# Layer-normed rows kept turned in DRAM, raw rows of 257 in the sum of the exps, and a constant in the last feature: one change to a graph layer on one core

## The chip, the core and the metric

The kernel runs on one NeuronCore of a Trainium2 chip. Its engines are TensorE (PE, the matmuls; PEld are its weight loads), VectorE (DVE), ScalarE (ACT), GpSimd (POOL) and SyncE (SP, which issues DMAs); 16 DMA engines move data between DRAM and SBUF. Each engine takes its own instructions in program order and waits on semaphores. The metric is the device time of one launch in microseconds (us), median of several runs. Before the change it is 3415.76 us (three runs, 3410.22 to 3417.28).

## The reference, cut to what matters

50000 nodes with 256 features, 25000 weighted edges. `xn` is the layer norm of x. Three blocks are computed:

```
xn = layernorm(x)                                   # no gain, no bias
gnn = two graph convolutions of xn (W1, b1, W2, b2), each mixed 0.9 : 0.1 with its input
mix: k = softmax over the NODES of xn @ Wk;  context = k.T @ (xn @ Wv), per head
     out = (xn @ Wq) @ context;  gate = sigmoid(gelu(LN(xn) @ Wg1 + bg1) @ Wg2 + bg2)
     mix = (out * gate) @ Wproj + bproj
x = x + gnn + mix
x = x + ffn(layernorm(x))                           # sign(x @ W) * (|x| @ |W|) and a bias
```

The softmax over nodes is kept as a running maximum and two running sums: the matrix `gsum` = sum over nodes of exp(key) times the row of features, and the sums of the exps themselves.

## The kernel before

The rows are cut into 98 tiles of 512 rows (128 partitions with 4 rows of 256 each); the last tile overlaps the one before. The program is a set-up stage (tiles named `i_`) and four stages that each run over all 98 tiles, with a barrier between two stages. Every engine has its own loop (`walk`), written out by hand as `step(t)` with lookahead (`a.ahead(k)`), so the order on each engine is the order of the calls in `step`; semaphores join the engines. Products that need more precision than float32r are made of three float32r matmuls of high and low parts (`product`, line 204).

Set-up: edge tables, the degrees, and the weights with their parts. Stage **g**: statistics of a tile (DVE), roots by `pow` on POOL, `normalize` on ACT, eight transposes on PE (`turn`), the parts `xTh` (ACT, from PSUM) and `xTl` (DVE, from PSUM, in `rest`), then for each of the four rows `product` into `pPQ` and a matmul of `ones` with `s_parts` (line 725) that adds one constant row, the second convolution's share of the first bias. ACT (`scaled`) and DVE (`first_step`) drain `pPQ` into `qs` and `h1`, and SP stores both.

Stage **k** reads x again, normalizes and turns it again, makes the same parts, stores both parts to DRAM (`xth_d`, `xtl_d`) for stage m, and x plus a hundredth of `xn` (`base`, the tensor `xb`) as the start of the node sums. Its PE step is `keys` (12 float32r matmuls into `pK`), the transposes of the next tile, `exp_sums` of the tile before (float32, `xn` against the turned exps `en`), `edge_sums`, and `exp_rows` (eight transposes of the exps). DVE takes the running maximum, ACT the exps with an accumulator for their sums, which DVE adds to `esum`. POOL gathers messages (`k_xg`), and scatters the summed messages of a tile with an add in DRAM; a scatter waits until the scatter before has landed.

Stage **m** reads the two parts back and computes hidden layer, gate, output, projection and the second step's messages; `alike` makes the equality matrix of the edges, and four small DVE operations turn it into the scatter's rows `rowi`. Around PE's `pGt` runs a ring of dependences: `gate` (ACT tanh), `gated` (DVE), `yTh` (ACT), `rest_of_gated` (DVE, `yTl`), then on DVE `coefs`, `join`, `scale_hidden`, then gelu and `hid_s` on ACT, `rest_of_hidden` on DVE, and `pGt` of the next tile. Stage **f** is the last block; the change doesn't touch it.

Of the kernel before, what the change touches and what calls it, by code (L numbers as in the profile page):

```python
# [34 lines left out]
INFO = 8  # L35
# [65 lines left out]
def build_gps(nc, x, src, dst, edge_weight, W1, b1, W2, b2, Wqkv, Wproj, bproj, ln_g, ln_b,  # L101
# [7 lines left out]
    with ExitStack() as ctx:  # L109
# [33 lines left out]
        xth_d, xtl_d = dram("xth_d", (TILES, P, 2 * TILE)), dram("xtl_d", (TILES, P, 2 * TILE))  # L143
# [11 lines left out]
        s_parts, c_parts, e_parts = (sb(n, [P, 2, D], f32r) for n in ("s_parts", "c_parts", "e_parts"))  # L155
# [62 lines left out]
        with ExitStack() as s0:  # L218
# [32 lines left out]
            rows_ready, abs_ready, eps_added, split_r = sem("rows_ready"), sem("abs_ready"), sem("eps_added"), sem("split_r")  # L251
# [3 lines left out]
            N_LOADS = 19  # L255

            @block.sync
            def _(sp):
# [17 lines left out]
                for tile, v in ((b1_row, b1), (b2_row, b2), (bproj_row, bproj), (ffnb_row, ffn_b)):  # L276
                    sp.dma_start(tile[:, :], v.rearrange("(a n) -> a n", a=1).partition_broadcast(P)).then_inc(loaded, 16)
# [55 lines left out]
            def _(dve):  # L333
# [3 lines left out]
                ch = Chain(dve, dve_steps, 29, 0)  # L337
# [104 lines left out]
                dve.wait_ge(split_r, 1)  # L442
                pairs = ((wpq[:, :, :], wpq_s), (wqkv[:, :, D:2 * D], wk_s), (wproj[:, :, :], wproj_s), (wg1g[:, :, :], wg1g_s))
# [4 lines left out]
                dve.wait_ge(split_r, 2)  # L448
# [19 lines left out]
                for n, parts in enumerate((s_parts, c_parts, e_parts)):  # L468
# [4 lines left out]
            def _(pe):  # L473
# [16 lines left out]
                pe.wait_ge(loaded, 16 * N_LOADS)  # L490
                for area, w in ((pT[:, 0, :], w1), (pT[:, 1, :], wqkv), (pK[:, 0, :], wffn)):
# [28 lines left out]
        with ExitStack() as s1:  # L520
# [5 lines left out]
            r2, r2T = sb1("r2", [P, TILES, ROWS]), sb1("r2T", [TILES, TILE])  # L526
            xTh, xTl = ring1("xTh", 2, [P, 2, TILE], f32r), ring1("xTl", 2, [P, 2, TILE], f32r)
# [4 lines left out]
            x_in = sems("x_in", 4)  # L532
# [3 lines left out]
            xT_p, hi_r, lo_r, pq_p, q_r, h_r, hcol_r = (  # L536
                sem("xT_p"), sem("hi_r"), sem("lo_r"), sem("pq_p"), sem("q_r"), sem("h_r"), sem("hcol_r"))
# [4 lines left out]
            def _(sp):  # L542
# [26 lines left out]
                for b in range(2):  # L569
                    sp.wait_ge(rows_out[b], 32 * (TILES // 2))  # L570
                sp.wait_ge(r2_out, 16)

            @block.gpsimd
            def _(pool):
# [54 lines left out]
                pool.memset(esum[:, :], 0.0)  # L629
                for b in range(2):  # L630
# [1055 lines left out]
```

## Time and profile before

| | us |
|---|---|
| median of three runs | 3415.76 |
| the profiled execution | 3416.07 |
| its span, first to last instruction | 3414.3 |
| PE busy | 3203.7 (94%) |
| DVE busy | 2698.1 (79%) |
| ACT busy | 2144.2 (63%) |
| POOL busy | 2075.2 (61%) |

The span is 1.8 us shorter than the execution. Busy times overlap on an engine where one instruction starts before the one ahead has ended. The set-up ends at about 193 us, stage g at 895, k at 1765, m at 2768; f ends the program. The granted TensorE clock is 0.98 of full speed over the span. A stage's time per tile is read from the distance between two starts of the same instruction of two neighbouring tiles.

### The profile page before, as it was taken

How to read it: one execution, taken by the hardware profiler on the slowest of the kernel's cores; microseconds unless marked ns; L12 is line 12 of the kernel's file. 1: busy time of each engine (PE TensorE's matmuls, PEld its weight loads, DVE VectorE, ACT ScalarE, POOL GpSimd, SP SyncE). 2: the span in 40 equal slices, each digit the busy share in tenths (PEclk: the TensorE clock that was granted, in tenths of full speed). 3: DMA queues.
4: the chain of work that ended last, by engine and by line, in shares of the span. 5: the costliest groups of instructions: out<-in, count | busy, mean ns of one | idle time of the engine just before them, and what ended most of it. 6: DMA issues, size and time to landing. Idle time of an engine off the chain costs nothing. (4 is left out here: it accounts for less than half of the span.)

```text
span 3414.3 us, 68947 instructions
## 1 busy us (share of the span) xinstructions
PE 3203.7 (94%) x17506; PEld 2717.1 (80%) x17506; DVE 2698.1 (79%) x7635; ACT 2144.2 (63%) x4025; POOL 2075.2 (61%) x2383
## 2 busy tenths in 40 slices
PE   7879999999799999999989999999999969999998
PEld 4558888888688888888878888888888857777777
DVE  8967777777588888888857777777777769999997
ACT  0047777666588888888855555555555547777776
POOL 0046666666566676666645656666665647777776
PEclk9989999999899999999999999999999989999999
DMA  1046666666699999999979999999999957777775
GB/s 45 4 159 231 225 233 230 226 224 229 235 318 318 314 314 320 316 317 314 316 232 322 305 306 309 303 308 305 305 310 304 294 189 245 250 246 250 248 248 183
DMA packets 326632, 883.45 MB, mean 259 GB/s; under 512 B 47676, under 2 KB 125309, under 8 KB 326583
## 3 DMA queue, kind: packets, MB, share of 16 engines
q1 hardware_dynamic: 245047, 778.35, 65.9%
q0 software_dynamic: 81536, 104.53, 15.0%
q8 instruction: 20, 0.33, 0.0%
q14 instruction: 29, 0.24, 0.0%
HBM read 467.86 MB, written 414.85 MB: 259 GB/s over the span
## 5 line engine op out<-in xcount | busy, mean ns | idle before, releaser
L1224 POOL DMA_INDIRECT agg_d<-m_comb,m_rowi x196 | 330.9, 1688 | 324.7 <-ACT m_comb L1441 118.4
L877 POOL DMA_INDIRECT h_d<-k_comb,k_rowi x196 | 339.6, 1733 | 220.6 <-ACT k_comb L1105 177.9
L1526 POOL TENSOR_TENSOR f_x2b<-f_x,ffnb_row 128x256 f32<-128x256 f32 x392 | 357.2, 940 | 134.6 <-issue 72.1
L1624 PE MATMUL f_pA<-wabsT,f_absx 128*128 128x256 f32 x1568 | 370.9, 379 | 0.0
L582 POOL TENSOR_TENSOR g_roots<-g_ve,minus_half 128x8 f32<-128x8 f32 x98 | 164.1, 1675 | 322.6 <-DVE g_ve L657 313.1
L1008 PE MATMUL k_pG<-k_xn,k_en 128*128 128x256 f32 x1568 | 354.8, 379 | 1.4 <-ACT k_en L1099 1.4
L1624 PEld LDWEIGHTS f_pA<-wabsT,f_absx 128*128 128x128 f32 x1568 | 298.0, 190 | 41.9
L1008 PEld LDWEIGHTS k_pG<-k_xn,k_en 128*128 128x128 f32 x1568 | 290.3, 190 | 37.1 <-ACT k_en L1099 1.6
L763 ACT ACTIVATE g_qs<-g_pPQ,g_dv 128x256 f32<-128x256 f32 x392 | 185.6, 473 | 211.6 <-PE g_pPQ L725 153.2
L204 PE MATMUL g_pPQ<-wpq_hi,g_xTh 128*128 128x512 f32 x784 | 317.3, 405 | 0.0
L204 PE MATMUL g_pPQ<-wpq_lo,g_xTh 128*128 128x512 f32 x784 | 311.1, 397 | 0.0
L204 PE MATMUL g_pPQ<-wpq_hi,g_xTl 128*128 128x512 f32 x784 | 309.7, 395 | 0.0
L686 DVE SCALAR_TENSOR_TENSOR g_h<-g_qs,g_dv,g_pPQ 128x256 f32<-128x256 f32 x392 | 182.4, 479 | 126.6 <-ACT g_qs L763 125.8
L745 ACT ACTIVATE g_xn<-g_xt,g_roots 128x256 f32<-128x256 f32 x392 | 232.4, 594 | 38.7 <-DVE g_r L670 38.7
L858 POOL DMA_INDIRECT k_xg<-q_d,k_info x196 | 217.9, 1112 | 59.6 <-issue 59.3
L1212 POOL DMA_INDIRECT m_xg<-h_d,m_info x196 | 210.2, 1073 | 60.0 <-issue 60.0
L616 POOL DMA_INDIRECT g_dvd<-dinv_d,g_info x196 | 195.0, 995 | 66.6 <-issue 64.2
L204 PE MATMUL m_pZ<-wproj_hi,m_yTl 128*128 128x256 f32 x784 | 221.3, 282 | 0.0
L204 PE MATMUL m_pZ<-wproj_lo,m_yTh 128*128 128x256 f32 x784 | 220.5, 281 | 0.0
L1056 ACT ACTIVATE k_xn<-k_xt,k_roots 128x256 f32<-128x256 f32 x392 | 212.6, 596 | 11.8 <-DMA k_drow<-drow_d 11.8
L204 PE MATMUL m_pZ<-wproj_hi,m_yTh 128*128 128x256 f32 x784 | 220.0, 281 | 0.0
L1641 ACT ACTIVATE f_xf<-f_x,f_nmr,f_rstd 128x256 f32<-128x256 f32 x392 | 203.2, 600 | 22.5 <-DVE f_nmr L1571 22.5
(271 smaller groups left out, 9575.5 us busy)
## 6 DMA issues: line engine op xcount, KB each, us to landing
h_d<-g_h SPq DMA_DIRECT2D x98, 528.0 KB
m_h<-h_d SPq DMA_DIRECT2D x98, 528.0 KB, 4.8
g_xt<-in_x SPq DMA_DIRECT2D x98, 512.0 KB, 5.3
q_d<-g_qs SPq DMA_DIRECT2D x98, 512.0 KB
k_xt<-in_x SPq DMA_DIRECT2D x98, 512.0 KB, 6.2
xth_d<-k_xTh SPq DMA_DIRECT2D x98, 512.0 KB, 3.8
xtl_d<-k_xTl SPq DMA_DIRECT2D x98, 512.0 KB, 4.7
agg_d<-k_xb SPq DMA_DIRECT2D x98, 512.0 KB, 6.3
```

What stands on the lines that cost most here:

```text
L204: last = te.matmul(result, left(k, l), right(k, r), start=start and k == 0 and n == 0, stop=stop and k == 1 and n == len(PASSES) - 1)
L616: pool.indirect_dma_start(dvd[a.u][:, c:c + 1], None, dinv_d[:, :], where).then_inc(dvd_in, 16)
L745: done = a_.activation(xn[a.b][:, r, :], xt[a.u][:, r, :], ACT.Identity, bias=roots[a.u][:, 2 * ROWS + r:2 * ROWS + r + 1], scale=roots[a. ...
L858: pool.indirect_dma_start(xg[a.u][:, c, :], None, q_d[:, :], where).then_inc(g_in[a.u], 16)
L877: pool.indirect_dma_start(h1_d[:, :], where, comb[a.b][:, c, :], None, compute_op=ALU.add).then_inc(scattered, 16)
L1008: last = te.matmul(pG[:, c, :], en[a.b][:, r, c * P:(c + 1) * P], xn[a.u][:, r, :], start=r == 0, stop=r == ROWS - 1)
L1056: last = a_.activation(xn[a.u][:, r, :], xt[a.u][:, r, :], ACT.Identity, bias=roots[a.u][:, 2 * ROWS + r:2 * ROWS + r + 1], scale=roots[a. ...
L1212: pool.indirect_dma_start(xg[a.u][:, c, :], None, h1_d[:, :], where).then_inc(g_in[a.u], 16)
L1224: pool.indirect_dma_start(agg2_d[:, :], where, comb[a.b][:, c, :], None, compute_op=ALU.add).then_inc(scattered, 16)
L1526: last = pool.tensor_tensor(x2b[a.b][:, r, :], x2[a.u][:, r, :], ffnb_row[:, :], ALU.add)
L1624: last = te.matmul(halves(pA)[:, r, :], absx[a.b][:, k, r * P:(r + 1) * P], wabsT[:, k, :], start=False, stop=r % 2 == 1 and k == 1)
L1641: last = a_.activation(xf[a.b][:, r, :], x2[a.u][:, r, :], ACT.Identity, bias=nmr[a.u][:, r:r + 1], scale=rstd[a.u][:, r:r + 1])
```

## The change

Five things are changed together.

- **A constant in the last feature.** A layer-normed row sums to zero, so its last feature is minus the sum of the others. The set-up subtracts the last row of each weight from the other rows; stage g writes only 255 features of `xn` and keeps 1.0 in the last column, and the constant row is added into the last row of `wpq`. The matmul with `s_parts` goes. Six more broadcasts are loaded in the set-up.
- **The turned tile is stored once.** In stage g ACT copies the transposes from PSUM to `xTf` (float32, four buffers), SP stores it to `xT_d`, and DVE makes both parts from SBUF (a cast and a subtraction). Stage k loads `xTf` and makes the parts again (ACT, DVE); so does stage m (one ACT copy, one DVE subtraction a tile). `xth_d` and `xtl_d` go.
- **No normalizing and no transposes in stage k.** `base` works on raw x with the scale and shift of each row: two rows on ACT, two on DVE.
- **Rows of 257.** `exp_sums` multiplies raw x, of 256 columns and one more that holds the row's divisor (`std_all`, kept in stage g, copied by POOL), with exps scaled by each row's root (`take_exps`, now four operations). Column 257 of `gsum` is then the sum of the exps; `accum_out`, `rsum` and `esum` go. The mean is taken off once, at the start of stage m. x is loaded into rows of 257 elements, and this load now waits for `exp_sums` of the tile that had the buffer.
- **The scatter's rows are kept.** Stage k writes them into `info_all`; stage m copies them on POOL (`of_rows`) and drops the accumulators and the four DVE operations.

```diff
-        xth_d, xtl_d = dram("xth_d", (TILES, P, 2 * TILE)), dram("xtl_d", (TILES, P, 2 * TILE))
+        xT_d = dram("xT_d", (TILES, P, 2 * TILE))
...
+                v.scalar_tensor_tensor(wpq[:, 1, 0:D], s_row[:, :], ident[:, P - 1:P], wpq[:, 1, 0:D], ALU.mult, ALU.add).then_inc(split_r, 1)
...
+                    v.tensor_copy(of_pair(std_all, a.t), ve[a.u][:, 0:ROWS])
...
-                    for c in range(2):
-                        dve.wait_ge(hi_r, 2 * a.t + c + 1)
-                        last = v.tensor_tensor(xTl[a.b][:, c, :], pT[:, c, :], xTh[a.b][:, c, :].bitcast(f32), ALU.subtract)
-                    last.then_inc(lo_r, 1)
+                    dve.wait_ge(xT_r, 2 * (a.t + 1))
+                    after(dve, pq_p, ROWS * (a.t - 1))
+                    v.tensor_copy(xTh[a.b][:, :, :], xTf[a.u][:, :, :]).then_inc(hi_r, 1)
+                    dve.wait_ge(hi_r, a.t + 1)
+                    v.tensor_tensor(xTl[a.b][:, :, :], xTf[a.u][:, :, :], xTh[a.b][:, :, :].bitcast(f32), ALU.subtract).then_inc(lo_r, 1)
...
-                        product(te, pPQ[:, r, :], rows_of(parts, r), whole(wpq_s), True, False)
-                        te.matmul(pPQ[:, r, 0:D], ones[:, :], s_parts[:, 0, :], start=False, stop=True).then_inc(pq_p, 1)
-
+                        product(te, pPQ[:, r, :], rows_of(parts, r), whole(wpq_s), True, True).then_inc(pq_p, 1)
+
+                pe.wait_ge(zeroed, 1)
...
+                        after(sp, xb0_r, a.t - 3)
+                        after(sp, xb1_r, a.t - 3)
+                        after(sp, g_p, a.t - 3)
+                        sp.dma_start(xt[a.u][:, :, 0:D], tile_rows(x, a.t).rearrange("p (r w) -> p r w", r=ROWS)).then_inc(x_in[a.u], 16)
...
+                    pool.tensor_copy(xt[a.u][:, :, D], of_pair(std_all, a.t)).then_inc(roots_r, 1)
...
-                            last = te.matmul(pG[:, c, :], en[a.b][:, r, c * P:(c + 1) * P], xn[a.u][:, r, :],
+                            last = te.matmul(pG[:, c, 0:D + 1], en[a.b][:, r, c * P:(c + 1) * P], xt[a.u][:, r, :],
...
-                    transposes(a.ahead(1))
                     exp_sums(a.ahead(-1))
...
-                        a_.activation(fresh[0], fresh[1], ACT.Exp, bias=negmax[a.b][:, c:c + 1], accum_out=rsum[a.b][:, c:c + 1])
+                        a_.activation(eT[:, c, :], pK[:, c, :], ACT.Exp, bias=negmax[a.b][:, c:c + 1])
...
+                    rest(a.ahead(1))
                     rest_of_gated(a)
...
+                    first_parts(a.ahead(1))
                     act.wait_ge(gate_p, a.t + 1)
```

**Stage g, DVE, one step** (`g_qs`, `g_pPQ`: the drained products; `g_roots`, `g_r`: the roots of a later tile). Before:

```order
L648 BN_STATS g_stat<-g_xt 128x6 x4
L652 BN_AGGR g_mv<-g_stat 128x2 x4
L656 TENSOR_SCALAR g_ve<-g_mv 128x4
L657 TENSOR_SCALAR g_ve<-g_mv 128x4
L677 TENSOR_TENSOR g_xTl<-g_pT,g_xTh 128x512 x2
L684 COPY g_h<-g_dv 128x4
L686 SCALAR_TENSOR_TENSOR g_h<-g_qs,g_dv,g_pPQ 128x256 x3
```

Now, the same piece:

```order
L675 BN_STATS g_stat<-g_xt 128x6 x4
L679 BN_AGGR g_mv<-g_stat 128x2 x4
L683 TENSOR_SCALAR g_ve<-g_mv 128x4
L684 TENSOR_SCALAR g_ve<-g_mv 128x4
L705 CAST g_xTh<-g_xTf 128x1024
L707 TENSOR_TENSOR g_xTl<-g_xTf,g_xTh 128x1024
L713 COPY g_h<-g_dv 128x4
L715 SCALAR_TENSOR_TENSOR g_h<-g_qs,g_dv,g_pPQ 128x256 x3
```

The two subtractions that read PSUM have become a cast and one subtraction that read SBUF alone, in the same place of the step.

**Stage k, PE, the middle of a step** (from the last matmul of the keys to the first of the edge sums). Before:

```order
L204 MATMUL k_pK<-k_xTh,wk_hi 128x512
L204 MATMUL k_pK<-k_xTl,wk_hi 128x512
L204 MATMUL k_pK<-k_xTh,wk_lo 128x512
L198 MATMUL k_pT<-ident,k_xn 128x128 x8
L1008 MATMUL k_pG<-k_xn,k_en 128x256 x8
L1019 MATMUL k_pC<-k_msg_hi,k_same 128x256
```

Now:

```order
L207 MATMUL k_pK<-k_xTh,wk_hi 128x512
L207 MATMUL k_pK<-k_xTl,wk_hi 128x512
L207 MATMUL k_pK<-k_xTh,wk_lo 128x512
L1045 MATMUL k_pG<-k_xt,k_en 128x257 x8
L1056 MATMUL k_pC<-k_msg_hi,k_same 128x256
```

The eight transposes have left, and the sums of the exps follow the keys at once.

**Stage m, DVE, one step** (`m_zb`: `join`; `m_yT`, `m_yTl`: `gated` and its rest). Before:

```order
L1266 SCALAR_TENSOR_TENSOR m_same,m_cnt<-m_drow,m_info,tri 128x128
L1268 TENSOR_TENSOR m_rowf<-spare,m_info 128x2
L1271 SCALAR_TENSOR_TENSOR m_rowf<-m_cnt,m_rowf 128x2
L1273 TENSOR_TENSOR m_rowf<-m_rowf,m_info 128x2
L1277 CAST m_rowi<-m_rowf 128x2
L1297 TENSOR_TENSOR m_hid_s<-m_hid,m_hid_s 64x512
L1284 SCALAR_TENSOR_TENSOR m_msg_lo<-m_xg,m_c,m_msg_hi 128x256 x2
L1318 SCALAR_TENSOR_TENSOR m_zb<-m_h,m_dd,m_pZ 128x256 x2
L1303 SCALAR_TENSOR_TENSOR m_yT<-m_gT,m_pO 128x1024
L1307 TENSOR_TENSOR m_yTl<-m_yT,m_yTh 128x1024
```

Now:

```order
L1295 SCALAR_TENSOR_TENSOR m_same<-m_drow,m_info,tri 128x128
L1323 TENSOR_TENSOR m_hid_s<-m_hid,m_hid_s 64x512
L1304 SCALAR_TENSOR_TENSOR m_msg_lo<-m_xg,m_c,m_msg_hi 128x256 x2
L1344 SCALAR_TENSOR_TENSOR m_zb<-m_h,m_dd,m_pZ 128x256 x2
L1329 SCALAR_TENSOR_TENSOR m_yT<-m_gT,m_pO 128x1024
L1312 TENSOR_TENSOR m_xTl<-m_xTf,m_xTh 128x1024
L1333 TENSOR_TENSOR m_yTl<-m_yT,m_yTh 128x1024
```

The four small operations are gone from behind the equality matrix, and the subtraction for the next tile stands between `m_yT` and `m_yTl`.

## Rows read from the trace of the kernel before

**Rows 1.** Windows, stages g, k, m; columns stand in the answer's first line.

```profile
core 0: us, PE busy (x) PEld busy (x) DVE busy (x) ACT busy (x) POOL busy (x), PEclk, DMA share, GB/s
193.00:895.00 702.00, 685.56 (x3532) 576.06 (x3532) 520.52 (x1946) 475.14 (x981) 424.11 (x701) 0.99 0.62 220
895.00:1765.00 870.00, 858.67 (x4897) 759.31 (x4898) 697.17 (x2054) 692.95 (x1569) 589.37 (x581) 0.99 1.01 311
1765.00:2768.00 1003.00, 932.41 (x5317) 803.41 (x5315) 741.35 (x1874) 501.29 (x785) 596.12 (x588) 0.99 0.97 297
```

**Rows 2.** Timeline, stage g, PE: start us, duration us, instruction.

```profile
501.29 0.28 PE L725 MATMUL g_pPQ<-s_parts,ones 128*128 128x256 f32 x1
501.41 1.03 PE L198 MATMUL g_pT<-ident,g_xn 128*128 128x128 f32 x8
...
508.34 1.03 PE L198 MATMUL g_pT<-ident,g_xn 128*128 128x128 f32 x8
```

**Rows 3.** Waits, stage g, DVE: us in total, times, longest us.

```profile
DVE g_h L686 <- ACT g_qs L763: 125.8, 227, 1.9
```

**Rows 4.** Timeline, stage g, DVE, inside the same tile.

```profile
504.75 1.28 DVE L677 TENSOR_TENSOR g_xTl<-g_pT,g_xTh 128x512 fp32r<-128x512 f32 x2
505.95 0.16 DVE L684 COPY g_h<-g_dv 128x4 f32<-128x4 f32 x1
```

**Rows 5.** Groups by form, DVE, a cast of this shape: busy us, mean ns, idle.

```profile
L446 DVE CAST wpq_hi<-i_wpq 128x1024 fp32r<-128x1024 f32 x1 | 0.7, 685 | 0.0
```

**Rows 6.** Timeline, stage g, POOL, the roots of a tile.

```profile
505.12 1.68 POOL L582 TENSOR_TENSOR g_roots<-g_ve,minus_half 128x8 f32<-128x8 f32 x1 [2.16 <-DVE g_ve L657]
```

**Rows 7.** Timeline, start of stage g, PE and POOL.

```profile
196.30 1.97 PE L198 MATMUL g_pT<-ident,g_xn 128*128 128x128 f32 x8 [22.78 <-ACT g_xn L745]
...
198.65 1.89 POOL L631 MEMSET g_h<- 128x1056 f32 x2
```

**Rows 8.** Timeline, stage k, PE, middle of a step.

```profile
1301.83 1.03 PE L198 MATMUL k_pT<-ident,k_xn 128*128 128x128 f32 x8
1302.70 3.62 PE L1008 MATMUL k_pG<-k_xn,k_en 128*128 128x256 f32 x16
```

**Rows 9.** Timeline, stage k, POOL's scatters and the ACT copy they wait for.

```profile
1299.87 1.93 POOL L877 DMA_INDIRECT h_d<-k_comb,k_rowi  x1 [1.72 <-ACT k_comb L1105]
1302.11 1.59 POOL L877 DMA_INDIRECT h_d<-k_comb,k_rowi  x1 [0.30 <-issue]
...
1307.16 0.60 ACT L1105 ACTIVATE k_comb<-k_pC 128x512 f32<-128x512 f32 x1 [0.89 <-PE k_pC L1020]
...
1308.60 1.93 POOL L877 DMA_INDIRECT h_d<-k_comb,k_rowi  x1 [1.72 <-ACT k_comb L1105]
```

**Rows 10.** Line L877: what POOL waited for (us, times), and landing of its DMAs.

```profile
  ACT k_comb L1105: 177.9, 92
...
DMA to landing us min/median/max: 3.8/5.5/6.7
```

**Rows 11.** Timeline, stage m, DVE and ACT around the gate.

```profile
2300.27 1.22 DVE L1303 SCALAR_TENSOR_TENSOR m_yT<-m_gT,m_pO 128x1024 f32<-128x1024 f32 x1 [0.96 <-issue]
2302.70 1.22 DVE L1307 TENSOR_TENSOR m_yTl<-m_yT,m_yTh 128x1024 fp32r<-128x1024 f32 x1 [1.21 <-ACT m_yTh L1458]
...
2310.18 1.22 DVE L1303 SCALAR_TENSOR_TENSOR m_yT<-m_gT,m_pO 128x1024 f32<-128x1024 f32 x1 [0.95 <-issue]
...
2301.60 1.06 ACT L1458 ACTIVATE m_yTh<-m_yT 128x1024 fp32r<-128x1024 f32 x1 [1.43 <-DVE m_yT L1303]
...
2308.82 1.27 ACT L1454 ACTIVATE m_gT<-m_pGt,bg2c 128x512 f32<-128x512 f32 x2 [1.29 <-PE m_pGt L1398]
```

**Rows 12.** Timeline, stage m, POOL's gathers of a tile.

```profile
2301.84 1.02 POOL L1212 DMA_INDIRECT m_xg<-h_d,m_info  x1 [0.30 <-issue]
2303.16 1.61 POOL L1212 DMA_INDIRECT m_xg<-h_d,m_info  x1 [0.30 <-issue]
```

**Rows 13.** Timeline, stage f, POOL and DVE at the same time.

```profile
3002.57 3.67 POOL L1526 TENSOR_TENSOR f_x2b<-f_x,ffnb_row 128x256 f32<-128x256 f32 x4 [1.39 <-DVE f_res L1580]
...
3005.73 0.54 DVE L1565 TENSOR_SCALAR f_ve<-f_mv 128x4 f32<-128x4 f32 x1 [0.15 <-DVE f_mv L1561]
```

More of the change, by code:

```diff
@@ L467, in _ @@
                 ch.end()
-                for n, parts in enumerate((s_parts, c_parts, e_parts)):
+                for n, parts in enumerate((c_parts, e_parts)):
                     for r in range(2):
@@ L570, in _ @@
                     sp.wait_ge(rows_out[b], 32 * (TILES // 2))
+                for u in range(4):
+                    sp.wait_ge(xT_out[u], 16 * ((TILES + 3 - u) // 4))
                 sp.wait_ge(r2_out, 16)
@@ L883, in step @@
                     of_edges(a.ahead(4))
-                for u in range(3):
-                    of_roots(At(0, u))
                 for u in range(4):
@@ L893, in _ @@
                     gathers(At(0, u))
+                pool.wait_ge(st_r, 1)
+                for u in range(3):
+                    of_roots(At(0, u))
                 walk(pool, step)
@@ L943, in rest @@
                         return
-                    for c in range(2):
-                        dve.wait_ge(hi_r, 2 * a.t + c + 1)
-                        last = v.tensor_tensor(xTl[a.b][:, c, :], pT[:, c, :], xTh[a.b][:, c, :].bitcast(f32), ALU.subtract)
-                    last.then_inc(lo_r, 1)
+                    dve.wait_ge(hi_r, a.t + 1)
+                    v.tensor_tensor(xTl[a.b][:, :, :], xTf[a.u][:, :, :], xTh[a.b][:, :, :].bitcast(f32), ALU.subtract).then_inc(lo_r, 1)
                 def rest_of_messages(a):
@@ L1063, in first_parts @@
                         return
+                    act.wait_ge(x_in[a.u], 48 * (a.i + 1))
                     after(act, k_p, a.t - 1)
-                    after(act, tile_out[a.b], 48 * a.uses())
-                    for c in range(2):
-                        act.wait_ge(xT_p, 2 * a.t + c + 1)
-                        a_.activation(xTh[a.b][:, c, :], pT[:, c, :], ACT.Copy).then_inc(hi_r, 1)
+                    a_.activation(xTh[a.b][:, :, :], xTf[a.u][:, :, :], ACT.Copy).then_inc(hi_r, 1)
                 def first_of_messages(a):
@@ L1096, in take_exps @@
                     after(act, g_p, a.t - 1)
-                    for r in range(0, ROWS, 2):
-                        scale = tailmask[:, 0:1] if a.fixed() and a.t == TILES - 1 else 1.0
-                        last = a_.activation(en[a.b][:, r:r + 2, :], pE[:, r // 2, :].rearrange("p (r n) -> p r n", r=2), ACT.Copy, scale=scale)
+                    for r in range(ROWS):
+                        factor = last_rstd if a.fixed() and a.t == TILES - 1 else roots[a.u]
+                        last = a_.activation(en[a.b][:, r, :], pE[:, r // 2, (r % 2) * D:(r % 2 + 1) * D], ACT.Copy, scale=factor[:, r:r + 1])
                     last.then_inc(en_r, 1)
@@ L1436, in first_of_messages, with first_parts @@
                     last.then_inc(mhi_r, 1)
+                def first_parts(a):
+                    if not a.live():
+                        return
+                    act.wait_ge(xT_in[a.u], 48 * (a.i + 1))
+                    after(act, o_p, a.t - 1)
+                    a_.activation(xTh[a.b][:, :, :], xTf[a.u][:, :, :], ACT.Copy).then_inc(hi_r, 1)
                 def take_sums(a):
```

245 lines of the change are left out of this document (132 added, 113 removed).

## The prediction, made before the result was known

> **What bounds the kernel now.** I read the windows of the three stages first. In stage g PE is busy for 685.56 of 702 us, in k for 858.67 of 870, in m for 932.41 of 1003; the next engine, DVE, for 520.52, 697.17 and 741.35 [rows 1]. The reader is to see two kinds of stage. In g and k PE is the limit: on its timeline instruction follows instruction. Between two starts of the transposes in g lie 508.34 - 501.41 = 6.93 us a tile [rows 2], and between two scatters of neighbouring tiles in k 1308.60 - 1299.87 = 8.73 [rows 9]. DVE in g waits for PE's products by way of ACT: 125.8 us in all, 1.28 a tile [rows 3]. In m PE has gaps, 70 us in the stage, and a ring of dependences sets the period: `gated` to `gated` is 2310.18 - 2300.27 = 9.91 us [rows 11], and its steps follow each other within 0.1 us: tanh ends at 2308.82 + 1.27 = 2310.09, `gated` starts at 2310.18; a tile earlier `gated` ends at 2301.49, `yTh` runs from 2301.60 to 2302.66, `yTl` starts at 2302.70. The second thing that can set a stage is the memory system: the DMA engines are busy for 1.01 and 0.97 of the time in k and m, for 0.62 in g [rows 1].
>
> All terms are made against the profiled execution, 3416.07 us, of which 3414.3 are the span; the median of three runs, 3415.76, differs from it by 0.3, which I neglect. A measurement of this kernel can tell about 0.2%, 7 us, from no change.
>
> **Stage g: -41 us.** Removed: four matmuls of the constant row. Each takes 0.28 us by itself, but the next instruction starts 501.41 - 501.29 = 0.12 later [rows 2], so PE gains 4 x 0.12 = 0.48 a tile and would run at 6.45. The question is DVE. It is occupied for 6.93 - 1.28 = 5.65 a tile. The two subtractions out of PSUM took 505.95 - 504.75 = 1.20 to the next instruction's start [rows 4]. In their place come a cast of 128x1024, 0.685 [rows 5], of which I count 0.60, since neighbouring instructions overlap by some 0.08 here (504.75 + 1.28 = 506.03 against 505.95 [rows 4]); the wait for that cast, 0.15 by the nearest row of DVE waiting for its own work [rows 13]; and a subtraction of 128x1024, 1.22 by `yTl` of the same form [rows 11], 1.14 after the same overlap. A small copy of the divisors is added, 0.07 of start-to-start time (I take half of the 0.16 of [rows 4]). That is +0.60 + 0.15 + 1.14 + 0.07 - 1.20 = +0.76, and DVE comes to 6.41: level with PE's 6.45. Two engines that are level, with semaphores between them, run a little slower than either: I take 6.50, -0.43 x 98 = -42, rounded to -41. The bounds are -46 (PE alone, 6.45 and some of the ramp) and -25 (DVE at 6.67). ACT's copy of the turned tile has the work of the copy that made `xTh`. SP issues one store of 512 KB a tile more, which at the stage's 220 GB/s and a share of 0.62 leaves the DMA engines at about 0.62 x (220 + 75)/220 = 0.83 at the old period and 0.9 at the new: hidden.
>
> **The same, by a rule.** The row first: POOL's root of a tile runs from 505.12 to 506.80 [rows 6], and DVE's copy at 505.95 took 0.16 inside it [rows 4], so these two did not stop each other. In stage f, however, a DVE instruction on four columns took 0.54 and ended at 3006.27, 0.03 after POOL's additions had ended at 3006.24 [rows 13]: there DVE seems to have stood behind POOL. The Trainium skill, "SBUF — State Buffer", section "Who interferes with whom", says that DVE with two inputs in SBUF shares a read port with GpSimd's reads, and that the one that comes second waits for the other's whole instruction. The old subtraction had one input in PSUM, the new one has both in SBUF, so the page speaks against this part of the change. By it the subtraction would wait for the root and the stage would get slower; without it the sum above holds. This is a rival below, priced from rows.
>
> **Stage k: -70 us.** The eight transposes leave: 1302.70 - 1301.83 = 0.87 a tile [rows 8], -85 us if nothing else comes up. The 16 matmuls get a 257th column each, 1/256 of their 3.62 [rows 8], +0.01. PE would run at 7.87. ACT and DVE get lighter: on ACT the four rows of `normalize` become two rows of `base`, the accumulators' readings go; on DVE one `base` of 128x1024 becomes two of 128x256, and the second subtraction reads SBUF, as in m, 1.22. ACT's two copies of the turned exps become four of half the size. Both engines were busy for 692.95 and 697.17 of 870 us, 7.1 a tile [rows 1], less than PE's new 7.87, and stay under it. What can be late next is POOL. A scatter waits until that of the tile before has landed. From a tile's first scatter to its second are 1302.11 - 1299.87 = 2.24 [rows 9]; from issue to landing 3.8, 5.5 or 6.7 (shortest, median, longest) [rows 10]; and POOL's restart I take as the 0.84 between the end of ACT's copy (1307.76) and the scatter (1308.60) [rows 9]. So the chain closes in 2.24 + 3.8 + 0.84 = 6.9 at the shortest and 8.6 at the median. Today it is seldom the last: 92 of the waits at this line are for ACT's copy, 177.9 us [rows 10], 1.9 each. For the median speaks that POOL's instructions stretch beside new two-input subtractions (a gather 1.61 instead of 1.02 beside `yTl` [rows 12, 11]). For a shorter landing speaks the traffic: a tile moved 311 GB/s x 8.88 us = 2.76 MB [rows 1], and 1 MB of stored parts becomes 0.5 MB of loaded `xTf`, so the scatter's packets queue behind less. I take a landing of 4.9, between shortest and median: 8.0, -0.72 x 98 = -70. Bounds: -84 (PE alone) and -15 (8.58). The new waits of x's load for `exp_sums` of the tile that had the buffer queue SP's next load and store behind them, but the load is issued more than a step before its first reader, against a landing of 6.7 at the most: hidden.
>
> **Stage m: +3 us.** DVE gets a subtraction of 1.14, placed before `yTl`, where DVE waits 1.21 for ACT's `yTh` [rows 11]. ACT gets a copy of 128x1024, 1.06 by `yTh`, placed before tanh, where ACT waits 1.29 [rows 11]. Both fit, with 0.07 and 0.23 to spare; with nothing to spare in DVE's case I count 0.03 a tile, +3, and bounds of 0 and +10. Four small DVE operations go, off the ring in front of `join`, and POOL copies eight bytes a partition more. PE's loads and waits change from DMA to DVE's semaphore, a step earlier: nothing. A tile moves 0.5 MB less.
>
> **The ends: +5 us.** PE's first transposes now wait until POOL has zeroed; they started at 196.30, and the last of those memsets ended at 198.65 + 1.89 = 200.54 [rows 7]: +4. Six broadcasts and five more subtractions in the set-up, +1; the mean taken off at the start of m, two reductions and two small steps, +2.4 (1.23 us each with overlap would be the most, by `gated`'s 1.22 for 1024 elements [rows 11]); no normalizing and turning before k's first keys, -2.5. Bounds 0 and +12.
>
> Sum: -41 - 70 + 3 + 5 = -103, 3416 - 103 = **about 3312 us**.
>
> **The rivals.** (B) The scatters hold k. If landing stays at its median, or POOL's busier port eats what the traffic gives, the period is 8.5: -22 instead of -70, 3360. For it: a share of 1.01 of the DMA engines [rows 1]. Against it: ACT's copy comes last 92 times [rows 10]. (C) Slower: POOL's root stops DVE in g. If the subtraction comes 0.3 after the root has begun, it waits 1.4 of the root's 1.68 [rows 6]; DVE at 6.41 + 1.4 = 7.81 a tile against 6.93, +86 instead of -41, **3439**. It decides from a wait of 0.52 a tile on, where DVE comes to 6.93. The Trainium skill, "SBUF — State Buffer", section "Who interferes with whom", would have it so. The 0.16 inside the root [rows 4] speaks against it, and the root can shift to a place where DVE waits anyway. (D) In m the subtraction does not fit, as ACT's `yTh` ends before it is done: at worst 1.14 x 98 = 112 on the ring, 3312 - 3 + 112 = 3421, no change. (E) A moving row at a pitch of 257 elements is read at half the pace: the 16 matmuls took 3.62 [rows 8], so +355 at most, 3667; nothing in the trace shows such a pitch. (G) The ring of m is not the limit but DMA is, and with 0.5 MB less the stage falls to PE's own 932.41/98 = 9.51 a tile against 9.91 [rows 1, 11]: -39 instead of +3, 3270.
>
> **How the numbers follow.** Forecast 0.56, own range 3285 to 3350 (from -46 - 84 to -25 - 50, with the ends); B 0.22; G 0.08; C 0.08; D 0.04; E 0.02. Faster: 0.56 + 0.22 + 0.08 = 0.86; same: D, 0.04; slower: C and E, 0.10. The range from 3275 to 3385 holds the forecast and B with its bounds (k at -15 and g at -25 give 3383), and leaves out C, D, E and most of G, 0.2.
>
> **What would show it.** In g: transposes 6.45 to 6.55 apart, no matmul of `s_parts`, DVE's wait for `g_qs` nearly gone. A subtraction far longer than 1.22 and ending with the root is C. In k: keys followed at once by `k_pG` and its 16 matmuls in 3.3 us (7 is E); scatters 8.0 apart, some of them released by a landing; most of them by a landing at 8.5 is B. In m: `m_yTl` still within 0.1 of `yTh`'s end (D if later), and `gated` 9.9 apart (G if 9.5). The forecast is wrong above all if the landing time moves otherwise than the traffic.

## The result, and the profile after

The changed kernel takes 3744.01 us (median) against 3414.66 for the kernel before: a ratio of 1.0965, 95% interval 1.0943 to 1.0986. The forecast was 3312, the range 3275 to 3385, so the sign and the size were both missed. The profiled execution has a span of 3747.3 us, 333.0 more than the 3414.3 of before. Split at PE's first and last instruction of each stage, by the timelines of both kernels:

| stretch | before, us | after, us | difference | forecast |
|---|---|---|---|---|
| start to PE's first transposes of g | 196.3 | 199.5 | +3.2 | ends, +5 in all |
| stage g | 689.8 | 769.9 | +80.1 | -41 |
| end of g to start of k | 14.6 | 23.4 | +8.8 | in the ends |
| stage k | 865.2 | 840.4 | -24.8 | -70 |
| end of k to start of m | 9.2 | 13.4 | +4.2 | in the ends |
| stage m | 989.7 | 1250.9 | +261.2 | +3 |
| the rest (f is the same) | | | +0.3 | 0 |

The windows of the three stages of the changed kernel, with the columns of [rows 1]:

```profile
199.50:969.40 769.90, 666.18 (x3140) 537.12 (x3140) 604.52 (x2015) 458.41 (x976) 496.79 (x679) 0.96 0.76 265
992.80:1833.20 840.40, 794.90 (x4116) 682.40 (x4116) 632.77 (x1948) 603.41 (x1274) 615.71 (x675) 0.98 0.91 258
1846.60:3097.50 1250.90, 1030.50 (x5312) 876.31 (x5312) 806.32 (x1375) 602.59 (x883) 628.92 (x682) 0.90 0.72 197
```

PE was busy for 98% of g and 99% of k before [rows 1]; now it is busy for 87%, 95% and, in m, 82%. It has less to do in g and k and yet waits, and in m its granted clock falls from 0.99 to 0.90 as well. The DMA engines are less busy than before in k and m, and busier in g, 0.76 against 0.62.

**Stage m.** The timelines of DVE, ACT and PE around one gating, which answer to [rows 11]:

```profile
2709.79 1.27 ACT L1494 ACTIVATE m_gT<-m_pGt,bg2c 128x512 f32<-128x512 f32 x2 [0.90 <-PE m_pGt L1430]
...
2711.15 1.22 DVE L1329 SCALAR_TENSOR_TENSOR m_yT<-m_gT,m_pO 128x1024 f32<-128x1024 f32 x1 [1.40 <-issue]
2712.29 1.22 DVE L1312 TENSOR_TENSOR m_xTl<-m_xTf,m_xTh 128x1024 fp32r<-128x1024 f32 x1
2713.57 1.23 DVE L1333 TENSOR_TENSOR m_yTl<-m_yT,m_yTh 128x1024 fp32r<-128x1024 f32 x1
...
2702.05 0.50 PE L207 MATMUL m_pH<-m_xTh,wg1g_hi 128*128 128x512 f32 x1 [2.17 <-DVE m_xTl L1312]
2713.56 0.52 PE L207 MATMUL m_pH<-m_xTh,wg1g_hi 128*128 128x512 f32 x1 [2.17 <-DVE m_xTl L1312]
```

The new subtraction (L1312) fits between `gated` and `yTl` just as forecast, and `yTl` is not late. But the next tile's first product on PE starts 0.05 us after the subtraction's end and has waited 2.17 us for it. Before, PE's step of the next tile needed only loads from DRAM and ran on while ACT and DVE were at tanh and the gating. Now it needs `m_xTl`, which DVE makes behind the gating, which waits for tanh, which waits for the last product of PE's own step. So the whole of PE's step has become part of the ring. The waits of PE in the stage say it in one line (us in total, times, longest):

```profile
PE m_pH L207 <- DVE m_xTl L1312: 215.5, 98, 4.3
```

**Stage g.** What POOL waited for and who waited for its gathers (line L643; L616 before), with the time from issue to landing, first after, then before:

```profile
L643 POOL DMA_INDIRECT g_dvd<-dinv_d,g_info x196: 942/1042/1658, 208.3 to 970.9; - x196
...
  POOL info_all L636: 142.3, 91
...
DMA to landing us min/median/max: 2.3/5.4/6.9
```

```profile
L616 POOL DMA_INDIRECT g_dvd<-dinv_d,g_info x196: 940/973/1221, 204.9 to 882.9; - x196
...
  POOL info_all L609: 65.8, 41
...
DMA to landing us min/median/max: 2.3/2.6/5.7
```

POOL gathers the degrees of a tile's edges and multiplies them one tile later. The median landing of these small gathers has gone from 2.6 to 5.4 us, and 91 of 98 multiplications wait for it. On POOL's and ACT's timelines one tile looks like this:

```profile
569.27 0.59 POOL L621 COPY g_dv<-dv_all 128x4 f32 x1
569.94 1.18 POOL L614 COPY st_all<-g_roots 128x12 f32 x1
571.30 1.68 POOL L609 TENSOR_TENSOR g_roots<-g_ve,minus_half 128x8 f32<-128x8 f32 x1 [0.17 <-issue]
574.50 0.20 POOL L636 TENSOR_TENSOR info_all<-g_info,g_dvd 128x2 f32 x1 [1.52 <-DMA g_dvd<-dinv_d,g_info]
575.32 1.04 POOL L643 DMA_INDIRECT g_dvd<-dinv_d,g_info  x1 [0.62 <-issue]
...
577.78 0.48 POOL L621 COPY g_dv<-dv_all 128x4 f32 x1
...
578.38 0.47 ACT L793 ACTIVATE g_qs<-g_pPQ,g_dv 128x256 f32<-128x256 f32 x1 [3.27 <-POOL g_dv L621]
```

Behind the multiplication at 574.50 stand the next gathers and then the copy of `g_dv` at 577.78, for which ACT has waited 3.27 us. The root at 571.30 waits no longer for DVE, as it did in [rows 6], where POOL had 2.16 us to spare. POOL's own loop is now the longest: two gathers, the landing of the second, the multiplication, and the gathers of the next tile. The copies and the root lie inside the landing and leave 1.52 us of waiting in this tile.

**Stage k.** PE's sums of the exps, POOL's scatters of three tiles, and one ACT copy of the summed messages, for [rows 8, 9]:

```profile
1667.00 3.64 PE L1045 MATMUL k_pG<-k_xt,k_en 128*128 128x257 f32 x16
...
1656.99 1.78 POOL L913 DMA_INDIRECT h_d<-k_comb,k_rowi  x1 [0.78 <-ACT k_comb L1131]
1659.07 1.59 POOL L913 DMA_INDIRECT h_d<-k_comb,k_rowi  x1 [0.31 <-issue]
...
1665.59 1.84 POOL L913 DMA_INDIRECT h_d<-k_comb,k_rowi  x1 [0.81 <-ACT k_comb L1131]
...
1674.62 1.83 POOL L913 DMA_INDIRECT h_d<-k_comb,k_rowi  x1 [2.22 <-DMA h_d<-k_comb,k_rowi]
...
1664.67 0.60 ACT L1131 ACTIVATE k_comb<-k_pC 128x512 f32<-128x512 f32 x1 [1.28 <-DMA h_d<-k_comb,k_rowi]
```

The 16 matmuls of 257 columns take 3.64 us where those of 256 took 3.62 [rows 8]: a pitch of 257 costs nothing. From scatter to scatter are 8.60 and 9.03 us. The profile names ACT's copy for the scatters at 1656.99 and 1665.59, but that copy belongs to the next tile (the one at 1664.67 waits for the same landing as the scatter at 1665.59). Counted by tiles, from tile 20 to tile 89, a scatter starts 8.56 us (median) after its own tile's copy has ended and 0.94 after the scatter before it has landed; in the kernel before it started 0.85 after its own copy. So the landing holds the scatters now. On PE 57 of 97 tiles take 7.9 us, as PE would have it, 12 take 8 to 9 and 28 take 9 to 10.9; the mean over the stage is 8.51.

### The profile page after: what moved, and what is told of

Read it like the earlier page. It is cut to its first block and busy times, and to the rows that moved or that the text cites. A ratio compares the mean times of both kernels' runs of the same rounds, so it can differ in the third digit from the quotient of the medians.

```text
span 3747.3 us, 66507 instructions
## 1 busy us (share of the span) xinstructions
PE 3217.5 (86%) x16330; PEld 2673.2 (71%) x16330; DVE 2798.0 (75%) x7153; ACT 2143.6 (57%) x3829; POOL 2227.6 (59%) x2580
## 5 line engine op out<-in xcount | busy, mean ns | idle before, releaser
L913 POOL DMA_INDIRECT h_d<-k_comb,k_rowi x196 | 320.7, 1636 | 166.8 <-ACT k_comb L1131 57.1
L1045 PE MATMUL k_pG<-k_xt,k_en 128*128 128x257 f32 x1568 | 359.1, 381 | 5.9 <-ACT k_en L1125 5.5
L1045 PEld LDWEIGHTS k_pG<-k_xt,k_en 128*128 128x128 f32 x1568 | 294.8, 189 | 60.0 <-ACT k_en L1125 10.9
L1344 DVE SCALAR_TENSOR_TENSOR m_zb<-m_h,m_dd,m_pZ 128x256 f32<-128x256 f32 x392 | 169.8, 473 | 191.1 <-PE m_pZ L207 191.1
L1236 POOL DMA_INDIRECT m_xg<-h_d,m_info x196 | 267.3, 1364 | 60.1 <-issue 33.0
L207 PE MATMUL m_pH<-m_xTh,wg1g_hi 128*128 128x512 f32 x196 | 96.2, 491 | 215.5 <-DVE m_xTl L1312 215.5
L890 POOL DMA_INDIRECT k_xg<-q_d,k_info x196 | 233.9, 1193 | 59.4 <-issue 59.1
L643 POOL DMA_INDIRECT g_dvd<-dinv_d,g_info x196 | 207.8, 1060 | 93.2 <-issue 87.1
L774 ACT ACTIVATE g_xn<-g_xt,g_roots 128x255 f32<-128x255 f32 x392 | 232.1, 593 | 26.0 <-DVE g_r L698 26.0
L201 PE MATMUL g_pT<-ident,g_xn 128*128 128x128 f32 x784 | 112.8, 290 | 130.0 <-ACT g_xn L774 103.5
L1329 DVE SCALAR_TENSOR_TENSOR m_yT<-m_gT,m_pO 128x1024 f32<-128x1024 f32 x98 | 119.6, 1221 | 137.6 <-issue 135.2
```

The source lines that it names most:

```text
L207: last = te.matmul(result, left(k, l), right(k, r), start=start and k == 0 and n == 0, stop=stop and k == 1 and n == len(PASSES) - 1)
L643: pool.indirect_dma_start(dvd[a.u][:, c:c + 1], None, dinv_d[:, :], where).then_inc(dvd_in, 16)
L774: done = a_.activation(xn[a.b][:, r, 0:D - 1], xt[a.u][:, r, 0:D - 1], ACT.Identity, bias=roots[a.u][:, 2 * ROWS + r:2 * ROWS + r + 1], sc ...
L890: pool.indirect_dma_start(xg[a.u][:, c, :], None, q_d[:, :], where).then_inc(g_in[a.u], 16)
L913: pool.indirect_dma_start(h1_d[:, :], where, comb[a.b][:, c, :], None, compute_op=ALU.add).then_inc(scattered, 16)
L1045: last = te.matmul(pG[:, c, 0:D + 1], en[a.b][:, r, c * P:(c + 1) * P], xt[a.u][:, r, :], start=r == 0, stop=r == ROWS - 1)
```

## The experiments

All tile periods below are the mean distance between the starts of the same PE instruction in neighbouring tiles over a stage (in the changed kernel 7.85 in g, 8.51 in k, 12.56 in m).

**One line moved in m.**

```diff
                     rest_of_messages(a.ahead(1))
+                    rest(a.ahead(1))
                     join(a.ahead(-1), 0)
                     gated(a)
-                    rest(a.ahead(1))
                     rest_of_gated(a)
```

> The changed kernel with one line moved: in stage m DVE makes the low part of the next tile before it joins and gates, not after. Theory (order): PE's first product of a tile waits for this subtraction, which stands behind tanh and the gating of the tile before, so PE's whole step was pulled into the ring; moved ahead, m goes from 12.56 us a tile back to about 9.9 to 10.2, and the kernel to 3480 to 3510. Rival (port): the subtraction with two inputs in SBUF and POOL stop each other, and the added copies load ACT and DVE; the work is the same, so m stays above 12 and the kernel above 3690.

3491.34 us; m at 10.00 a tile, g and k as they were (7.83, 8.50). DVE and PE, from the timeline and the waits of the stage:

```profile
2300.76 1.22 DVE L1312 TENSOR_TENSOR m_xTl<-m_xTf,m_xTh 128x1024 fp32r<-128x1024 f32 x1
2301.89 0.86 DVE L1344 SCALAR_TENSOR_TENSOR m_zb<-m_h,m_dd,m_pZ 128x256 f32<-128x256 f32 x2
2302.68 1.21 DVE L1329 SCALAR_TENSOR_TENSOR m_yT<-m_gT,m_pO 128x1024 f32<-128x1024 f32 x1
2305.10 1.23 DVE L1333 TENSOR_TENSOR m_yTl<-m_yT,m_yTh 128x1024 fp32r<-128x1024 f32 x1 [1.21 <-ACT m_yTh L1498]
...
PE m_pGt L1429 <- DVE m_hid_s L1323: 61.1, 96, 0.7
PE m_pH L207 <- DVE m_xTl L1312: 2.0, 1, 2.0
```

The same subtraction, 1.22 us long, now ends before the gating, and PE waits for it once instead of 98 times. What is left of PE's waits is the old one of the ring, 0.64 a tile. So 253 us of the loss were the place of one line (some 100 of them by way of the clock, as a later run shows). That POOL and the subtraction stop each other can't be much of it, since the subtraction and POOL's work are the same.

**Distance on POOL in g.** Two semaphores for the gathers instead of one, and:

```diff
                     tile_roots(a.ahead(3))
-                    coefs(a.ahead(-1))
+                    coefs(a.ahead(-2))
                     gathers(a)
```

> The changed kernel, but in stage g POOL multiplies a tile's edge degrees two tiles after their gathers, not one. Theory (landing): POOL's loop in g is closed by the landing of its own gathers, which the added store of 512 KB a tile makes later; with a tile more of distance g falls from 7.85 us a tile to 6.5 to 6.9, the kernel to 3610 to 3655. Rival (port): DVE's cast and subtraction on SBUF hold POOL's copies and root up; g stays above 7.5 and the kernel above 3700.

3603.28 us; g at 6.48 a tile, k and m as they were (8.52, 12.56). POOL waits for DVE again, as before the change, and no longer for its own gathers:

```profile
POOL g_roots L609 <- DVE g_ve L685: 125.5, 89, 1.5
```

This is all that kept g from the forecast: 6.48 against the 6.50 of the prediction. The gathers still take 4.5 us (median) to land, at a DMA share of 0.92, but POOL waits for them only once. The gap between g and k closes too (834.9 to 851.2, 16.3 us instead of 23.4).

**The subtraction of g out of PSUM again.**

```diff
-  v.tensor_tensor(xTl, xTf, xTh, ALU.subtract)
+  v.tensor_tensor(xTl, pT, xTh, ALU.subtract)      # and PE's next transposes wait for it
```

> The changed kernel, but in stage g the subtraction reads the turned tile from PSUM, so that one of its two inputs is in SBUF, as before the change; the store of the turned tile stays. Rival (port): POOL's copy of 1.18 us and DVE's waits beside it go, g falls from 7.85 us a tile to about 7.0, the kernel to about 3660. Theory (landing): the traffic is the same, g stays at 7.5 to 7.9, the kernel at 3710 to 3745.

3727.61 us; g at 7.71 a tile. Groups by line on POOL, from 250 to 850 us (count, busy us, mean ns), first of this kernel, then of the changed kernel:

```profile
L621 POOL COPY g_dv<-dv_all 128x4 f32 x78 | 21.4, 274 | 0.3
...
L614 POOL COPY st_all<-g_roots 128x12 f32 x78 | 14.8, 190 | 0.0
```

```profile
L621 POOL COPY g_dv<-dv_all 128x4 f32 x76 | 44.8, 590 | 0.4
L614 POOL COPY st_all<-g_roots 128x12 f32 x76 | 34.2, 450 | 0.0
```

POOL and DVE do stop each other, in the other direction than the rival had it: with two inputs in SBUF it was POOL's copies that stretched, by 0.3 us each on average (1.18 once, above), and not DVE's subtraction, which takes 1.22 in both. That is worth 0.14 us a tile of the 0.8 to 1.4 that g lost. With POOL's distance, in the run before this one, the same subtraction leaves the two copies at 0.21 and 0.19. POOL's wait for the landing is the main cause.

**A quarter of the turned tile.** Both the store and the loads of `xT_d` move `[:, 0:256]` of 1024 columns from the fifth tile on.

> The changed kernel, but from the fifth tile on only a quarter of each turned tile is stored in g and loaded in k and m; the rest of the buffer keeps the data of an earlier tile. That takes 384 KB a tile out of each of the three stages and leaves the instructions of all engines. If the landing of POOL's gathers and scatters behind that traffic sets g and k: g from 7.85 to 6.6 to 7.0 a tile, k from 8.51 to 7.9, m unchanged at 12.5, the kernel at 3580 to 3640. If ports or the order of instructions set them: above 3700.

3614.85 us; g at 7.20 (6.6 to 7.0 was expected), k at 7.86, m at 12.56 a tile. In g POOL's wait for the landing from 250 to 850 us halves, and in k the engines that waited for landings hardly do:

```profile
POOL info_all L637 <- DMA g_dvd<-dinv_d,g_info: 58.3, 51, 2.2
...
POOL h_d L915 <- DMA h_d<-k_comb,k_rowi: 4.4, 1, 4.4
```

(In the changed kernel these two waits are 108.2 and 54.9 us.) So in k 384 KB a tile less beside POOL's scatters is enough to bring them in time: 7.86 a tile is PE's own time. In m, where the order holds PE, 384 KB a tile change nothing.

In g the bytes are worth 0.65 us a tile and are only a part: with three quarters of the added store gone the gathers still land in 4.6 us (median; 5.4 in the changed kernel, 2.6 before). The moment of issue counts as much. In the kernel before, SP's last transfer of a tile and POOL's next gather lie 3.4 us apart in this tile:

```profile
503.74 0.35 SPq L546 DMA_DIRECT2D g_xt<-in_x  x1
507.14 1.04 POOL L616 DMA_INDIRECT g_dvd<-dinv_d,g_info  x1 [0.17 <-issue]
```

Of its 156 gathers in the middle of the stage, the 96 issued 3 us or more after SP's last transfer landed in 2.5 us (median), the 54 issued within 1 us in 4.9. In the changed kernel 126 of 156 go out within 1 us (575.32, above, is 0.09 behind SP's load of x), in this run 131. What moved POOL's gathers to that moment was not tested.

**Work for PE in its wait.**

```diff
+  after(pe, hpre_r, a.t)                             # was behind the next wait
+  for n in range(8):
+      te.matmul(pH, wM_s[0][:, 0, 0:P], wM_s[0], start=True, stop=True)   # nobody reads it
   pe.wait_ge(lo_r, a.t + 1)
```

> The changed kernel, but in m PE multiplies eight times 512 columns that nobody reads, into the bank that the next product overwrites, while it waits for the low part of the next tile (about 1.9 of the 2.17 us of the wait). In the changed kernel two of three tiles take 13.05 us and one 11.51, and in the long ones the granted clock falls to 0.50 for some 3 us behind the wait. If the fall follows from PE's idle time, all tiles come to 11.5 us and the kernel to 3640 to 3660, though PE has more work. If it doesn't, m stays at 12.5 or gets longer by the work that sticks out, and the kernel is at 3740 or above.

3641.93 us: with some 1.9 us of useless matmuls in each of 98 tiles the kernel is 102 us faster, and every tile of m but the first takes 11.51. The clock explains it. First the changed kernel, two neighbouring tiles and then single microseconds of the long one; then a window of this kernel (columns as in [rows 1]; PEclk is the third from the end):

```profile
2700.00:2711.00 11.00, 8.95 (x53) 7.89 (x53) 7.81 (x14) 6.08 (x9) 5.91 (x8) 1.00 0.77 209
2711.00:2724.00 13.00, 10.83 (x56) 9.16 (x55) 8.25 (x14) 6.08 (x10) 6.37 (x8) 0.87 0.75 207
...
2712.00:2713.00 1.00, 0.00 (x0) 0.00 (x0) 1.00 (x2) 0.52 (x1) 0.70 (x2) 1.00 1.04 170
2713.00:2714.00 1.00, 0.44 (x2) 0.39 (x3) 0.94 (x2) 0.54 (x1) 1.00 (x1) 0.96 0.97 115
2714.00:2715.00 1.00, 1.00 (x4) 0.81 (x3) 1.00 (x3) 0.07 (x1) 0.70 (x2) 0.50 0.16 23
2715.00:2716.00 1.00, 1.00 (x3) 0.73 (x3) 0.68 (x2) 0.84 (x2) 1.00 (x4) 0.50 0.53 135
2716.00:2717.00 1.00, 1.00 (x4) 0.79 (x3) 0.75 (x2) 0.02 (x1) 0.12 (x2) 0.50 0.69 152
2717.00:2718.00 1.00, 1.00 (x5) 0.79 (x4) 0.60 (x2) 0.97 (x2) 0.00 (x0) 0.83 0.88 97
```

```profile
2700.00:2800.00 100.00, 97.39 (x547) 82.68 (x546) 69.97 (x122) 53.49 (x79) 54.73 (x59) 1.00 0.80 224
```

PE stands still from about 2711.4 to 2713.6; by the windows, the granted clock is 0.50 from about 2713.9 to 2717.3, the lower level of 1.2 GHz, and the tile takes 13.06 instead of 11.51 (`gated` at 2711.15 and again at 2724.21). This happens in two of three tiles, in a steady pattern. So of the 2.65 us a tile that m lost (12.56 - 9.91), about 1.05 (12.56 - 11.51) are the clock that the wait cost, and 1.6 the longer ring itself.

**The same distance on POOL in the kernel before.**

> The kernel before, with POOL's multiplication of the edge degrees in g two tiles after their gathers, and nothing else changed. Before the change POOL waits in g for DVE's variances and only in a third of the tiles for the landing. If the landing was already there and hidden, little is won: g from 7.03 to 6.93 us a tile, the kernel at 3400 to 3410. If the distance of one tile was harmless before, 3414.

3408.41 us, a ratio of 0.999, interval 0.9979 to 1.0000: g at 6.99 instead of 7.03 a tile, hardly to be told from no change. The distance of one tile was all but harmless while the gathers landed in 2.6 us.

**Both orders mended.**

> The changed kernel with both orders mended: in m the low part of the next tile is made ahead of the join and the gating, in g POOL multiplies the edge degrees two tiles after their gathers. If the two losses are independent they add: 3744 - 253 - 141 = 3350, with g at 6.48 us a tile, k at 8.5 and m at 10.0, and faster than the kernel before by 1.6 to 2.2%. If the gain in g is given back (k or m start with a fuller memory queue), above 3390.

3349.49 us against 3413.16, a ratio of 0.9814 (0.9797 to 0.9830). Its stages g, k and m:

```profile
198.20:834.60 636.40, 633.30 (x3140) 522.00 (x3140) 575.80 (x2015) 473.00 (x977) 439.97 (x683) 0.99 0.91 320
851.10:1680.70 829.60, 792.76 (x4116) 680.30 (x4116) 633.10 (x1948) 602.57 (x1274) 611.72 (x675) 0.99 0.92 261
1693.50:2693.00 999.50, 929.17 (x5312) 792.23 (x5312) 782.86 (x1375) 592.17 (x883) 602.19 (x682) 0.99 0.87 246
```

The two losses add up (3744 - 253 - 141 = 3350), g is bound by PE again (633.30 of 636.40), and this version beats both kernels. Against the kernel before it gains 53 us in g and 36 in k, and gives 10 back in m.

**Five runs on what is left in k**, all on top of both orders, where k takes 8.40 a tile. The six kernels above that share this stage k take 8.40 to 8.52, so a difference of 0.12 a tile, or 12 us, can't be told from no change.

More buffers for the summed messages (`comb` four instead of two):

> The kernel with both orders mended and, in k, four buffers for the summed messages instead of two, so that ACT's copy of a tile's sums no longer waits for the scatter two tiles back. Theory (chain): a scatter still waits for the landing of the one before, 8.5 us from start to start on average, so k stays at 8.4 to 8.5 a tile and the kernel at 3340 to 3355. Rival (buffers): ACT's wait for the landing is what makes PE late; k falls to 7.9 and the kernel to about 3295.

3353.65 us, k at 8.49: no gain. ACT's copy hardly waits for the landing now (5.7 us in all), and a scatter still starts 0.95 us (median) after the landing of the one before. So that copy is not what makes PE late; the scatters are, each waiting for the one before. Behind them POOL gathers the messages of a later tile, and for these ACT waits, 89.5 us in 40 tiles of k with both orders.

The part of the title undone: accumulators, x in rows of 256, no divisors.

```diff
-  a_.activation(eT[:, c, :], pK[:, c, :], ACT.Exp, bias=...)
+  a_.activation(eT[:, c, :], pK[:, c, :], ACT.Exp, bias=..., accum_out=rsum[:, c:c + 1])
-  te.matmul(pG[:, c, 0:D + 1], en, xt[:, r, :], ...)       # xt of 257 columns
+  te.matmul(pG[:, c, 0:D], en, xt[:, r, :], ...)           # xt of 256, and DVE adds up esum
```

> The kernel with both orders mended, and the part of the title undone: in k the exps are summed by ACT's accumulators and DVE again, x lies in rows of 256, its load is one piece of 4 KB a partition, and POOL copies no divisors; everything else of the change stays. ACT gets two accumulator readings of 0.2 us a tile and DVE two sums of 0.2 back, beside PE. Theory (memory queue): pieces of 1 KB instead of 4 KB hold the DMA engines longer, the scatters land later, and with 4 KB pieces k falls from 8.40 to 8.0 to 8.2 us a tile, the kernel from 3349 to 3315 to 3335. Rival (bytes alone): k stays at 8.4 to 8.5, the kernel at 3345 to 3360.

3355.20 us, k at 8.55, and a ratio to the kernel before of 0.9830 (0.9814 to 0.9847), whose interval overlaps that of the 257th column (0.9797 to 0.9830): the theory fell. Rows of 257 instead of accumulators change no more here than the same stage varies between kernels.

Rows without a gap, the 257th column kept (it reads the next row's first feature, so this run leaves the sums of the exps out):

> The kernel with both orders mended; the exps are still summed by a 257th column, but x lies in rows of 256 without a gap and is loaded in one piece of 4 KB a partition, so that the 257th column of a row is the first feature of the next one (the sums of the exps are therefore another quantity). No accumulators come back. It tells the load's pieces and the pitch of 257 from the accumulators: theory (memory queue): k at 8.0 to 8.2, the kernel at 3315 to 3335, as with the accumulators; rival: k at 8.4 to 8.5, no change from 3349.

3339.61 us, k at 8.33. The load of x lands sooner (median 4.4 us instead of 5.4), but the stage gains 0.07 a tile, less than the variation above, and the medians differ by 10 us. Pieces of 1 KB instead of 4 KB are not what holds the scatters up. This too went against the theory.

The load two tiles ahead, and the load of the turned tile three microseconds later:

```diff
-  load_tile(a.ahead(3))
+  load_tile(a.ahead(2))
```

> The kernel with both orders mended; in k SP loads a tile two tiles ahead instead of three, so that the load of x no longer waits for the sums of the exps of the tile that had the buffer, and nothing queues behind that wait. The bytes are the same. Theory (bytes): the scatter's landing is set by how much moves beside it; k stays at 8.3 to 8.5 us a tile, the kernel at 3340 to 3360. Rival (bunching): SP's wait lets the load of x, the store and the load of the turned tile go out within 1.5 us of each other, and the scatters land behind the bunch; without the wait k falls below 8.2, the kernel below 3330.

```diff
+  after(sp, en_r, a.t - 3)
   sp.dma_start(xTf[a.u], of_tile(xT_d, a.t))
```

> The kernel with both orders mended; in k the load of a turned tile also waits until the exps of the tile before have been copied, which puts it some 3 us behind the load of x and the store instead of right behind them. The bytes are the same. Theory (bytes): k stays at 8.3 to 8.5, the kernel at 3340 to 3360. Rival (bunching): three pieces of 512 KB spread over the tile let the scatters land sooner; k falls below 8.2, the kernel below 3330.

3390.33 and 3379.50 us, k at 8.85 and 8.76: both slower, which neither theory had. With the load two tiles ahead DVE waits for x itself in some tiles and ACT longer for the scatters' landing (58.7 us with three tiles ahead):

```profile
ACT k_comb L1132 <- DMA h_d<-k_comb,k_rowi: 112.2, 60, 3.8
...
DVE k_xb L947 <- DMA k_xt<-in_x: 58.8, 35, 3.7
```

In both runs a scatter starts 0.95 us (median) after the landing of the one before, and the landing takes 6.0 us on average (the second scatter of a tile) instead of 5.6 with both orders. So at the same bytes the moment of the loads is worth some 0.4 us a tile. Which moment would be best for the scatters was not found, and whether bytes or their moment decide remains open.

## Why the prediction was wrong, point by point

**Stage m, +3 forecast, +261 measured: a wait that was counted as nothing.** The prediction placed the subtraction in DVE's gap before `yTl` and the copy in ACT's gap before tanh, and both stand there. The step that failed is the sentence after it: that PE's waits change from DMA to DVE's semaphore, "a step earlier: nothing". The cost of a new wait isn't the length of the instruction waited for but where that instruction stands on its engine. `rest` stands behind `gated`, and `gated` behind PE's last product of the tile; so PE's next step was tied to the end of its last one. The ring could have been written down from the order listing alone: PE's step from `m_pH` to the end of `pGt`, tanh, `gated`, the subtraction, the next `m_pH`. In the rows above that is 2702.05 to 2709.79 = 7.74, to 2711.15 = 1.36, to 2712.29 = 1.14, to 2713.56 = 1.27, in all 11.51 us; the other 1.05 of the 12.56 is the clock. Rival D asked only whether the subtraction delays `yTl`. With the line moved the term comes out as +9.8 (999.5 against 989.7), at the upper bound of 0 to +10.

**Stage g, -41 forecast, +80 measured: "hidden" was said of the wrong transfer.** The engines' sum was right: with POOL's distance mended g takes 6.48 a tile against 6.50 forecast, and PE, not DVE, is the bound. (As a difference that is -54, past the bound of -46, since the 6.93 of the prediction is one pair of tiles and the mean of the stage before was 7.03.) The failed step is that the added store of 512 KB a tile was called hidden by the DMA engines' average share, 0.9, and that POOL's wait for its gathers had no term at all. The store is hidden; the gathers are not: their landing went from 2.6 to 5.4 us. Of this the store's bytes are shown for 0.8 (a quarter of them gives 4.6); the rest goes with the moment at which the gathers are issued, and what moved that stays open. The prediction looked at the landing of POOL's transfers in k and not in g, though POOL's only slack in g was the 2.16 of [rows 6], and behind its wait stood `g_dv` for ACT.

**The rule weighed in g.** The Trainium skill, "SBUF — State Buffer", section "Who interferes with whom", says that the second to come waits for the first. The rows agree, but the second was POOL: its copies of 0.20 and 0.19 took 0.59 and 0.45 on average beside DVE's cast and subtraction, and 0.27 and 0.19 with the subtraction out of PSUM. The long copy above, from 569.94 to 571.12, ended 0.04 after a subtraction that ran from 569.85 to 571.08. DVE's subtraction took 1.22 throughout. Rival C gave nearly the right time for g (7.81 against 7.85) for the wrong reason; the port was worth 0.14 of it.

**Stage k, -70 forecast, -25 measured: rival B.** The term that was mis-sized is the landing, taken as 4.9 us on the ground of less traffic. By the semaphores' updates in the traces, in the 88 middle tiles, the second scatter of a tile lands after 5.7 us on average, and in the kernel before after 5.1: the landing rose, though the traffic fell from 311 to 258 GB/s. With 1.98 from the first scatter to the second and a restart of 0.96 the chain closes in 8.6, as the prediction had it for the median, and the mean of 8.51 is B's 8.5. B's condition, a landing that stays, is near what came. Why the landing did not fall with the traffic stays open; a quarter of the turned tile brings it to 4.7. PE's own part (0.87 less, 0.02 more for 257 columns) was right, since 7.87 is what undisturbed tiles take.

**The ends, +5 forecast, +16 measured** (3.2 + 8.8 + 4.2). The wait for the zeroed buffers was right (+3.2 against +4). The 8.8 before k are mostly POOL's backlog out of g: with POOL's distance mended the gap is 16.3 instead of 23.4, against 14.6 before.

**The other rivals.** E (a pitch of 257 at half the pace) is out by the 3.64 us of 16 matmuls. G (m bound by the DMA engines) is out: with both orders mended m takes 10.0 at a DMA share of 0.87 instead of 0.97. D did not come about as told.

## What to carry to other kernels

When a change replaces a load by something an engine makes, look up what stands ahead of the maker on its own engine and follow that back; if it ends at the reader's last step, the reader has lost all its overlap, however short the maker is. When an edit adds traffic, list every short indirect transfer whose landing someone waits for, and give it distance before counting the traffic as hidden. A sum over engines that comes out right to 0.02 us a tile, as in g here, says nothing as long as such a chain may be longer.

## What the runs showed of the hardware beyond that

Behind a wait of 2.17 us on PE, once in a tile of 11 us, the granted clock fell to 0.50 for some 3.4 us in two of three tiles, which made them 1.55 us longer; eight matmuls without a use in that wait kept it at 1.00 and saved 102 us. The average load did not tell when small indirect gathers land: 2.6 us (median) at a DMA share of 0.62 and 220 GB/s, 5.4 at 0.76 and 265 GB/s, 4.6 at 0.91 and 320 GB/s with both orders mended. In one and the same stage of the kernel before they took 2.5 us when issued 3 us or more after SP's last transfer, and 4.9 when issued within 1 us.
